# Two banks for rope projections, another order in ScalarE's join steps, and three loads issued elsewhere

**Profile.** How to read it: one execution, slowest core, us unless ns; L and a number is a source line. 1 busy time by engine, 2 the same in 40 slices (tenths; PEclk the granted TensorE clock), 3 DMA queues, 4 the chain that set the end, 5 groups by cost and what they waited for, 6 DMA issues and landing times. The chain is left out here.

```text
span 3836.1 us, 46414 instructions; the slowest of 8 cores (3767.7 to 3836.1 us)
## 1 busy us (share of the span) xinstructions
PE 2821.2 (74%) x16360; PEld 1473.0 (38%) x16360; DVE 1411.1 (37%) x1695; ACT 1290.0 (34%) x1722; POOL 688.7 (18%) x679
## 2 busy tenths in 40 slices
PE   4999965477777729778977887993126735589998
PEld 2333322222222327556655665772112312233343
DVE  3455654345455421111111111114878856010111
ACT  3466753355456311001100110112564435212221
POOL 1123320144443011011101101111115530000000
PEclk9999987788888859999988999997568869699999
DMA  7100034300000771886397539105701124640011
GB/s 156 23 1 1 1 72 159 104 1 1 1 1 1 218 159 34 149 162 124 77 169 144 102 81 165 34 28 190 270 17 25 19 56 143 119 111 21 36 45 39
DMA packets 69566, 312.38 MB, mean 81 GB/s; under 512 B 16608, under 2 KB 17504, under 8 KB 63328
## 3 DMA queue, kind: packets, MB, share of 16 engines
q0 software_dynamic: 28736, 169.75, 24.5%
q1 hardware_dynamic: 40608, 139.66, 10.3%
HBM read 774.23 MB, written 78.64 MB: 222 GB/s over the span
## 5 line engine op out<-in xcount | busy, mean ns | idle before, releaser
L1265 PE MATMUL M_pg<-M_xT,M_w 128*128 128x256 bf16 x2944 | 386.5, 289 | 166.7 <-DMA M_w<-b_w,B_widx 166.7
L1293 ACT ACTIVATE M_gs<-M_pg 128x512 f32<-128x512 f32 x184 | 109.8, 597 | 948.5 <-PE M_pg L1265 941.8
L1321 DVE TENSOR_TENSOR M_g<-M_gs,M_pg 128x512 bf16<-128x512 f32 x184 | 126.5, 688 | 806.2 <-PE M_pg L1275 788.9
L1265 PEld LDWEIGHTS M_pg<-M_xT,M_w 128*128 128x128 bf16 x2944 | 300.0, 103 | 230.1 <-issue 175.5
L1275 PE MATMUL M_pg<-M_xT,M_w 128*128 128x256 bf16 x2944 | 362.9, 278 | 1.1 <-ACT M_gs L1293 1.1
L327 ACT ACTIVATE B_E<-B_pss 128x1024 bf16<-128x1024 f32 (+1 forms) x320 | 276.8, 897 | 193.5 <-PE B_pss L307 191.9
L1244 PE MATMUL M_py<-M_w,M_g 128*128 128x512 bf16 x1472 | 332.5, 379 | 0.0
L327 ACT ACTIVATE A_E<-A_pss 128x1024 bf16<-128x1024 f32 (+1 forms) x320 | 275.1, 899 | 117.8 <-PE A_pss L307 116.6
L1275 PEld LDWEIGHTS M_pg<-M_xT,M_w 128*128 128x128 bf16 x2944 | 295.0, 100 | 42.5 <-issue 1.4
L1226 POOL DMA_INDIRECT M_w<-b_w,B_widx x92 | 91.5, 995 | 1024.7 <-PE M_py L1244 1001.6
L1481 PE MATMUL D_psi<-D_U,D_wi 128*128 128x512 bf16 x1024 | 244.6, 382 | 22.0 <-DMA D_wi<-d_wiT 22.0
(11 more groups left out here) (280 smaller groups left out, 3953.9 us busy)
## 6 DMA issues: line engine op xcount, KB each, us to landing
xm<-J_x SPq DMA_DIRECT2D x48, 512.0 KB, 2.7
ys<-M_yo SPq DMA_DIRECT2D x46, 512.0 KB
J_x<-xm SPq DMA_DIRECT2D x32, 512.0 KB, 5.7
M_w<-b_w POOLq DMA_DIRECT2D x4, 3072.0 KB
A_x<-xin SPq DMA_DIRECT2D x16, 512.0 KB, 5.8
J_x<-xin SPq DMA_DIRECT2D x16, 512.0 KB, 5.6
res<-J_u SPq DMA_DIRECT2D x16, 512.0 KB, 4.0
B_r<-res SPq DMA_DIRECT2D x16, 512.0 KB, 6.0
```

The costliest lines, as they stand in the source:

```text
L1265: mm = t.matmul(pg[2 * m % 3][:, f * BT:(f + 1) * BT], wsl[s][:, dt * 512 + (2 * fp + f) * 128:dt * 512 + (2 * fp + f + 1) * 128], xT[j % ...
L1293: s.activation(out=gs[m % 2][:], in_=pg[2 * m % 3][:], func=AF.Silu).then_inc(sil_done.h, 1)
L1321: v.tensor_tensor(out=gb[n % 2][:, (m % 2) * 512:(m % 2 + 1) * 512], in0=gs[m % 2][:], in1=pg[(2 * m + 1) % 3][:], op=ALU.mult).then_inc(g ...
```

**Old kernel.**

- time, median of 3 runs: 4026.49 us (3847.39 to 4087.23)
- the profiled execution: 3837.69 us, span 3836.1 us on core 5
- spans of the other cores in it: 3767.7 to 3816.0 us
- mean granted TensorE clock, core 5: 0.872
- TensorE matmul busy: 2821.2 us (74%)
- VectorE, ScalarE, GpSimd busy: 1411.1 (37%), 1290.0 (34%), 688.7 (18%)
- PE busy, 110 to 200 us (attention A): 81.95 of 90
- PE busy, 800 to 940 us (attention B): 107.76 of 140, clock 0.85
- PE busy, 3180 to 3250 us (join J3): 41.78 of 70, clock 1.00, DMA share 0.46
- PE busy, 3250 to 3320 us (J3's end, router, FFN's start): 21.60 of 70, clock 0.59

**Task.**

```python
x = x + LN(attention(LN(x)))            # A: causal, 16 heads; q, k, v and output projections
x = x + LN(block(LN(x)))                # B: rmsnorm, rope attention with 4 kv heads, output projection,
                                        #    then rmsnorm, router, top 2 of 8 experts (silu(h w1) * h w3) w2
x = x + LN(wkv(LN(x)))                  # C: k, v, r projections, recurrence over time, output projection
x = x + LN(ffn(LN(x)))                  # D: relu(x wi + wi_b + lora of the top-1 expert) wo + wo_b
# rope: t * cos + rot(t) * sin
# LN(x) = (x - mean) / sqrt(var + 1e-5)
```

**Patch.** Six edits. (1) In attention B the projections alternate between the banks `pj[0]` and `pj[1]`, as in A; the turn of a unit writes the bank that it was projected into, and in the opening units it comes one projection later. (2) In the joins' ScalarE program, the evacuations of the transposes (tile k-5) and of the values (tile k-8) stand at the start of step k; they stood at its end, behind everything else. (3) The rope tables are loaded in J1, behind B's weights, and no longer in attention B; VectorE waits for them before its first sine. (4) The FFN's first weights (`D_wi`, four loads of 8192 columns) are issued in J3 once `C_wo` has landed; they stood in the FFN stage. The tile is allotted earlier, at the high end. (5) In the head stage the loads of A's k and q weights are issued after that of the v weights has landed, and behind the memset of ones. (6) Their order is k, then q.

```diff
@@ -226,14 +226,14 @@
         av = [K.sb(es, f"{tag}_av{i}", [128, CH], F32) for i in range(NR)]
         dn = [K.sb(es, f"{tag}_dn{i}", [128, CH], F32) for i in range(NR)]
         if rope:
-            cosf, sinf = [K.sb(es, f"{tag}_{n}", [128, T], BF16) for n in ("cos", "sin")]
+            cosf, sinf, tab_ld = swap
             raw = [K.sb(es, f"{tag}_raw{i}", [128, CH], BF16) for i in range(2)]
             t1 = K.sb(es, f"{tag}_t1", [128, CH], F32)
             t2 = [K.sb(es, f"{tag}_t2{i}", [128, CH], F32) for i in range(2)]
         pss = [K.ps(es, f"{tag}_pss{i}", [128, 2 * CH]) for i in range(2)]
         pav = K.ps(es, f"{tag}_pav", [128, 2 * CH])
         pj = [K.ps(es, f"{tag}_pj{i}", [128, CH]) for i in range(2)]
-        tab_ld, wo_ld = K.gsig("tab_ld"), wo[2]
+        wo_ld = wo[2]
         pj_done, qk_out, sw_done, t2_done, t1_done = [
             K.sig(n) for n in ("pj_done", "qk_out", "sw_done", "t2_done", "t1_done")]
         turned = K.sig("turned")
@@ -258,20 +258,16 @@
                     is_k, o, c = units[u]
                     w, width = (wk, NDT * 128 // (per_k if rope else 1)) if is_k else (wq, D)
                     if dt == 0:
-                        if rope and u > 0:
-                            t.wait_ge(*qk_out(u))
-                        if not rope and u > 1:
-                            t.wait_ge(*qk_out(u - 1))
-                    mm = t.matmul(pj[0 if rope else u % 2][:], w[:, dt * width + o * 128:dt * width + (o + 1) * 128],
+                        if u > 1:
+                            t.wait_ge(*(t2_done if rope else qk_out)(u - 1))
+                    mm = t.matmul(pj[u % 2][:], w[:, dt * width + o * 128:dt * width + (o + 1) * 128],
                                   U[:, dt * T + c * CH:dt * T + (c + 1) * CH], start=(dt == 0), stop=(dt == NDT - 1))
                     if dt == NDT - 1:
                         mm.then_inc(pj_done.h, 1)
 
                 def turn(u):
                     t.wait_ge(*qk_out(u + 1))
-                    if u > 0:
-                        t.wait_ge(*t2_done(u))
-                    t.matmul(pj[1][:], K.swapb[:], raw[u % 2][:], start=True, stop=True).then_inc(sw_done.h, 1)
+                    t.matmul(pj[u % 2][:], K.swapb[:], raw[u % 2][:], start=True, stop=True).then_inc(sw_done.h, 1)
 
                 def weigh(a):
                     j, qc, kb, col0 = step_of(a)
@@ -294,8 +290,10 @@
                 for u in range(unit_end[0]):
                     for dt in range(NDT):
                         project(u * NDT + dt)
-                    if rope:
-                        turn(u)
+                    if rope and u > 0:
+                        turn(u - 1)
+                if rope:
+                    turn(unit_end[0] - 1)
                 for s in range(NSTEP):
                     j, qc, kb, col0 = step_of(s)
                     if s % NST == 0:
@@ -334,16 +332,18 @@
                     if rope:
                         if u >= 2:
                             v.wait_ge(*t1_done(u - 1))
-                        v.tensor_copy(out=raw[u % 2][:], in_=pj[0][:]).then_inc(qk_out.h, 1)
+                        v.tensor_copy(out=raw[u % 2][:], in_=pj[u % 2][:]).then_inc(qk_out.h, 1)
                     else:
                         v.tensor_copy(out=dest(u), in_=pj[u % 2][:]).then_inc(qk_out.h, 1)
 
                 def sine(u):
                     c = units[u][2]
+                    if u == 0:
+                        v.wait_ge(*tab_ld(2))
                     v.wait_ge(*sw_done(u + 1))
                     if u >= 2:
                         v.wait_ge(*turned(u - 1))
-                    v.tensor_tensor(out=t2[u % 2][:], in0=pj[1][:], in1=sinf[:, c * CH:(c + 1) * CH],
+                    v.tensor_tensor(out=t2[u % 2][:], in0=pj[u % 2][:], in1=sinf[:, c * CH:(c + 1) * CH],
                                     op=ALU.mult).then_inc(t2_done.h, 1)
 
                 def divide(i):
@@ -358,12 +358,12 @@
                     v.reciprocal(out=dn[i % NR][:], in_=dn[i % NR][:]).then_inc(rc_done.h, 1)
 
                 ends = [s for s in range(NSTEP) if last_of_chunk(s)]
-                if rope:
-                    v.wait_ge(*tab_ld(2))
                 for u in range(unit_end[0]):
                     bring(u)
-                    if rope:
-                        sine(u)
+                    if rope and u > 0:
+                        sine(u - 1)
+                if rope:
+                    sine(unit_end[0] - 1)
                 for s in range(NSTEP):
                     if rope:
                         for u in swaps_at(s):
@@ -395,9 +395,6 @@
                     g.tensor_tensor(out=attn_o[:, j * T + qc * CH:j * T + (qc + 1) * CH], in0=av[i % NR][:],
                                     in1=dn[i % NR][:], op=ALU.mult).then_inc(norm_done.h, 1)
 
-                if rope:
-                    g.dma_start(out=cosf[:], in_=swap[0]).then_inc(tab_ld.h, 16)
-                    g.dma_start(out=sinf[:], in_=swap[1]).then_inc(tab_ld.h, 16)
                 g.dma_start(out=wo[0][:], in_=wo[1]).then_inc(wo_ld.h, 16)
                 if rope:
                     g.wait_ge(*tab_ld(2))
@@ -539,9 +537,10 @@
             @blk.gpsimd
             def _(g):
                 g.dma_start(out=values[0][:], in_=values[1]).then_inc(wv_ld.h, 16)
+                V.ones(g)
+                g.wait_ge(*wv_ld(1))
                 for tile, source, sig in fetch:
                     g.dma_start(out=tile[:], in_=source).then_inc(sig.h, 16)
-                V.ones(g)
 
             @blk.sync
             def _(y):
@@ -649,6 +649,10 @@
                         g.dma_start(out=tile[:], in_=source).then_inc(sig.h, 16)
                     if values is not None:
                         V.ones(g)
+                    if late:
+                        g.wait_ge(*w_ld(1))
+                    for tile, source, sig in late:
+                        g.dma_start(out=tile, in_=source).then_inc(sig.h, 16)
 
             if moe is not None:
                 @blk.gpsimd
@@ -766,6 +770,16 @@
             @blk.scalar
             def _(s):
                 for k in range(NTT + (5 if values is None else 8)):
+                    i = k - 5
+                    if 0 <= i < NTT:
+                        s.wait_ge(*tr_done(i + 1))
+                        s.activation(out=feature_cols(dst, i), in_=as_blocks(ptr[i % 2]),
+                                     func=AF.Identity).then_inc(out_done.h, 1)
+                    i = k - 8
+                    if i >= 0 and values is not None:
+                        s.wait_ge(*V.mm(i + 1))
+                        out, pv = V.place(i)
+                        s.activation(out=out, in_=pv, func=AF.Identity).then_inc(V.out.h, 1)
                     i = k - 1
                     if 0 <= i < NTT:
                         s.wait_ge(*P.nb_done(i + 1))
@@ -1423,13 +1427,12 @@
             K.end(q, n)
 
 
-def stage_ffn(K, U, xam, W, xin, xout):
+def stage_ffn(K, U, xam, W, wi, wi_ld, xin, xout):
 
     nc = K.nc
     NF = FD4 // 128
     CT = CH // 128
     with contextlib.ExitStack() as es:
-        wi = K.sb(es, "D_wi", [128, NF * 1024], BF16)
         wo = K.sb(es, "D_wo", [128, NF * 1024], BF16)
         inter = K.sb(es, "D_inter", [128, NF * CH], BF16)
         bt = K.sb(es, "D_bt", [128, FD4 // 4], BF16)
@@ -1447,9 +1449,6 @@
             @blk.gpsimd
             def _(g):
                 g.dma_start(out=bt[:], in_=W["BT4"]).then_inc(bt_ld.h, 16)
-                for f in range(4):
-                    g.dma_start(out=wi[:, f * 8192:(f + 1) * 8192], in_=W["wiT"][:, f * 8192:(f + 1) * 8192]
-                                ).then_inc(wi_ld[f].h, 16)
                 for f in range(4):
                     g.dma_start(out=wo[:, f * 8192:(f + 1) * 8192], in_=W["woT2"][:, f * 8192:(f + 1) * 8192]
                                 ).then_inc(wo_ld.h, 16)
@@ -1836,7 +1835,7 @@
         wq, wk = [K.sb(es_q, n, [128, NDT * D], BF16) for n in ("A_wq", "A_wk")]
         with contextlib.ExitStack() as es_t:
             wv = K.sb(es_t, "A_wv", [128, NDT * D], BF16)
-            stage_ln_head(K, "A1", xin, U, (wv, WA["wvT"], vp), ((wq, WA["wqT"], wq_ld), (wk, WA["wkT"], wk_ld)))
+            stage_ln_head(K, "A1", xin, U, (wv, WA["wvT"], vp), ((wk, WA["wkT"], wk_ld), (wq, WA["wqT"], wq_ld)))
         stage_attention(K, "A", U, wq, wk, vp, attn_o, (wq_ld, wk_ld), (wo, WA["woT"], wo_ld))
         es_q.close()
         es_h.close()
@@ -1844,17 +1843,20 @@
         vp = K.sb(es_h, "B_vp", [128, NTT * NKV * 96], BF16)
         wq2 = K.sb(es_q, "B_wq", [128, NDT * D], BF16)
         wk2, wv2 = [K.sb(es_q, n, [128, NDT * NKV * HD], BF16) for n in ("B_wk", "B_wv")]
+        cosf, sinf = [K.sb(es_q, n, [128, T], BF16) for n in ("B_cos", "B_sin")]
+        tab_ld = K.gsig("tab_ld")
         wq_ld2, wk_ld2 = K.gsig("wq_ld2"), K.gsig("wk_ld2")
         stage_join(K, "J1", xin, xm[0], H1, src=attn_o, weight=(wo, wo_ld), u_rows=res, rms_w=WB["ln1"],
```

(19 more changed lines are left out.)

**Effect.** Faster: a run takes 2.6% less time than it did.

| | before | after |
|---|---|---|
| time, median of 10 runs | 3846.58 us (3823.23 to 4087.23) | 3744.3 us (3734.27 to 3893.02) |
| ratio | | 0.9742, 95% interval 0.9718 to 0.9765 |
| span of the profiled execution, slowest core | 3836.1 us (core 5) | 3742.6 us (core 4) |
| span of core 5 | 3836.1 us | 3728.9 us |
| mean granted clock, core 5 | 0.872 | 0.881 |

The kernel is faster by 2.6%, or 102 us. Two of the three runs behind the 4026.49 us above fell into a slower state that the chip takes in some executions, whatever the kernel; the median of ten runs of the kernel before is 3846.58 us, and that is what the change is measured against.

The account below looks back on a forecast made before the run. Stages follow one another, so TensorE's waits inside a stage are its cost. 45 + 30 + 15 + 30 - 15 + 10 = 115 us, less some 10 for clock, off the timed runs' median: predicted 3900 us, range 3710 to 3945.

Parts of the forecast that it names:

- The starting point: Whole kernel: the sum is taken off the median of the timed runs before, which spread from 3847 to 4087 us.
- 10 for the clock: Whole kernel: a denser TensorE may lose some 10 us in granted clock.
- The first join: First join: evacuation moved to the front ends TensorE's wait; a tile takes about 10 us instead of 15.5; 45 us gained.
- the tail: End of the first join: counted with eight tiles in the 45 us gain.
- Attention B's steady part: Attention B: two banks remove most of the 52.1 us wait for VectorE's copy; 30 us net gained.
- The exponentials: Attention B: with two banks they come closer, leaving 30 us net of the 52.1 us wait.
- Attention B's start: Start of attention B: the tables' 9.08 us wait goes and overlapping units gives some 6 more; 15 us gained.
- The overlap of the first units: Start of attention B: overlapping the first eight units gives some 6 us.
- The FFN's weights: FFN: it loses its waits for weights, 22.0 and 11.2 us; 30 us gained.
- 15 lost in the third join: Third join: some 55 us of weight traffic delays it by about 15 us, with four tiles loaded ahead.
- The head: Head: letting the inputs pass between weight loads gives 10 us.

**Why the prediction was wrong in its time, and where its sum held.**

The main cause of the gain is the second bank in attention B. With that part alone undone the kernel took 3793.16 us instead of 3744.3, and B 510.8 us instead of 465.5. The second cause is the place of ScalarE's evacuations: with it alone undone, J1 took 202.4 us instead of 163.0 and the kernel 3785.45. The kernel before with these two edits alone took 3755.76 us, and 3846.58 without them.

**The starting point (the step that failed).** The terms of the sum came to 115 us less 10 for the clock, and 102 us were measured. But the forecast was taken off 4026 us, the median of three runs that spread over 240 us, and not off the profiled execution whose rows made up the sum, which took 3837.69 us. Ten runs of the kernel before gave a median of 3846.58. Taken off that, the 105 us give 3742 us, and 3744.3 was measured. Nor is 3900 us what the sum gives from 4026: that is 3921, and no reason stands for the other 21. As a time, 3900 us lies 1.4% above what the kernel before takes, so that it named no gain at all.

That the sum came within 3 us of the gain is luck in good part. Its terms missed in both directions, by up to 18 us (36 for 45, 48 for 30, 7 for 15, a loss of 22 for 15, none for 10, and a clock that gave where it was to cost 10), and the misses cancelled.

**The first join: 45 us expected, 36 measured.** The mechanism was right: TensorE's 66.8 us of waits for the value evacuation became 8.2, and the wait for VectorE's sum, 3.22 us a tile, took its place. A tile was to go from 15.5 us to 10, for eight tiles. But from the ninth tile's output projection to the sixteenth's there are seven periods and not eight, 14.8 us each on average before and 9.4 after, which makes 38 us; the first eight tiles took 2.6 us longer (65.1 to 67.7); and the tail, counted as part of the gain, gave nothing: from the start of the last output projection to the end of the join it took 29.7 us before and after.

**Attention B's steady part: 30 us expected, 48 measured.** As waits the 30 us were about right: on core 5 they fell by 32 us (111.0 to 78.6). But the price was not the one that was expected. The exponentials were to take back some 20 us, and took 1.3 (25.3 to 26.6); what took back was the turn, which now waits for the same copy (19.9 us, none before), and VectorE's sine, for which the projections wait (4.6). Before, then after (us in total, times, longest):

```profile
PE B_pj L265 <- DVE B_raw L337: 58.7, 23, 6.4
PE B_pss L307 <- ACT B_E L327: 25.3, 65, 0.9
```

```profile
PE B_pss L305 <- ACT B_E L325: 26.6, 60, 0.9
PE B_pj L270 <- DVE B_raw L335: 19.9, 8, 3.3
PE B_pj L263 <- DVE B_t L346: 4.6, 1, 4.6
```

The rest of the gain is the clock, which went the other way: a denser TensorE was expected to be granted less, but got more. With one bank, after a pause of 4.79 us the matmuls lasted 0.59 to 0.61 us instead of 0.39 at a granted clock of 0.50, the lower of the two levels, 1.2 GHz, instead of 2.4. In B the granted clock rose from 0.83 to 0.88 and TensorE's busy time fell from 383.6 to 367.3 us for the same work. With one bank and the tables early it stayed at 0.84, so it came with the second bank. The Trainium skill says as much (TensorE: Matmul & The Clock Gate, "What's actually happening"): the gate sets the clock by how busy the array has been, and idle time brings it to half; the trace agrees. The wait itself was not the copy's length: the copy (0.69 us) stood behind VectorE's division, four copies and a reciprocal of 3.35 us. With one bank and the reciprocal cut to one column, the waits for the copy fell from 58.7 to 21.8 us and B from 510.8 to 452.0.

**Attention B's start: 15 us expected, 7 measured.** The tables' wait of 9.08 us went. The overlap of the first units gave nothing: a unit took 3.22 us before and 3.50 after, because a bank is only free when VectorE's sine of its turned unit is done. With one bank and early tables the start took 28.1 us, with two 30.3. This term took two banks for an overlap, without asking what frees a bank.

**The FFN's weights: 30 us expected in the FFN, 15 lost in the third join.** Measured: 29.3 us gained (13.6 in the router's stretch, 13.8 up to the first output matmul, 1.9 behind it), 21.7 lost. The mechanism was right and the loss was undersized: with the weights on the DMA engines SyncE's load of a tile came every 14.8 us instead of 6.8, and TensorE stood once for 22.50 us. With this part alone undone the kernel took 3749.62 us, not told apart from 3744.3; from the third join to the end it took 688.7 us instead of 681.2. Another kernel that loads these weights in the FFN, the one with the second bank and ScalarE's order alone, took 684.7 there. So the whole move is worth some 4 to 8 us. The Trainium skill (DMA: Bandwidth & Descriptors, "Queues, rings and completion order") says that a DMA engine takes turns between its queues, packet by packet; the trace fits in that both moved: over 55 us of the third join the weights' queue had 77.0% of the engines' time and the tiles' 22.7%.

**The head: 10 us expected, none measured (122.7 to 122.4).** The tiles did come earlier: the fourth and fifth had their statistics taken from 31.0 and 33.5 us instead of 42.7 and 56.6. The time was lost one step later. These rows are TensorE's timeline in the head of the changed kernel:

```profile
41.83 3.62 PE L511 MATMUL A_pv<-A_wv,A_U 128*128 128x512 bf16 x16
56.90 1.01 PE L475 MATMUL A_ptr<-C_identb,A_h 128*128 128x128 bf16 x8 [11.46 <-ACT A_U L581]
64.92 6.24 PE L511 MATMUL A_pv<-A_wv,A_U 128*128 128x512 bf16 x16 [7.01 <-DVE A_vp L564]
...
71.44 3.62 PE L511 MATMUL A_pv<-A_wv,A_U 128*128 128x512 bf16 x16
```

VectorE evacuates the values of tile k-6 only after the statistics of tile k, and the seventh tile came at 61.95 us, behind the k and q weights. So the third value projection waited until 64.92 us, and the fourth began at 71.44, where before it began at 71.60.

**What to carry to other kernels.**

In an in-order engine program, an operation that another engine needs belongs before whatever in the same step waits for something late; look for what stands between the releaser's input and the releaser. A pause of the matmul engine costs more than its length, here 4.79 us of idleness and then some 5 us at half the clock, so removing it can give more than the wait that the profile counts. After a wait is taken away, look for who else waits for the same instruction: here the turn waited for the copy that the projections no longer waited for. Check a forecast's starting point against the profiled execution that its rows come from.

**What the hardware showed that was not expected.**

- A pause of 4.79 us brought matmuls from 0.39 to 0.59-0.61 us for about 5 us, at a granted clock of 0.50; with the pauses gone the granted clock in B rose from 0.83 to 0.88.
- When and in which order the head's weight loads are issued changed the granted clock of the first 120 us, 0.96 to 0.97 the old way and 0.91 to 0.93 the new way, on every core. The head took 122.0 to 124.2 us in all eight kernels, but attention A took 416.4 to 416.8 us in the three with the old way and 414.0 to 415.5 in the five with the new one. Why the low clock moves was not tried.
- Four loads that were moved to a stage with spare DMA time (a share of 0.46) filled the engines for 55 us (1.00) and more than doubled the period of a chain of store, then load (6.8 to 14.8 us): a stage whose transfers wait for one another has less room than its mean share of DMA says. Issuing the four loads one at a time, with gaps, was not tried.
